# Two relational graph layers on 50000 nodes: scatters that wait by a table for the dense blocks under them, and one dense half block beside each pair of chunks

## The chip, the cores and the metric

One Trainium2 chip, one of its cores. The metric is the device time of one launch in microseconds; a kernel's figure is the median of its runs.

## What is computed

`x` is 50000 x 128, float32. There are 25000 edges, each with a source, a target and one of 16 relations. The sources are uniform; the targets are sorted, and are made as `50000 * u ** 2`, so they are dense at the low end. Two layers are run, and the result is added to `x` and normalised by row:

```python
def _rgcn_layer(h, src, dst, rel, basis, w_comp, loop_w, bias):
    W = jnp.einsum('rb,bio->rio', w_comp, basis)          # 8 bases
    seg = dst.astype(jnp.int32) * N_REL + rel.astype(jnp.int32)
    agg = jax.ops.segment_sum(h[src], seg, num_segments=N_ENT * N_REL)
    msg = jnp.einsum('nri,rio->no', agg.reshape(N_ENT, N_REL, -1), W)
    return jax.nn.relu(msg + h @ loop_w + bias)
h = layer(x, ...layer 1...); h = layer(h, ...layer 2...)
out = layernorm(x + h)
```

## The kernel before, in words

Layers are called 0 and 1 here, as in the code. Each has two kinds of work.

**The sparse side.** The edges are cut into 196 chunks of 128 (`CH`), worked on in 98 pairs (`PAIRS`). GpSimd's queue gathers the source rows of each chunk with an indirect DMA (L497) into `sums`, all 196 of a layer one after the other. For each pair, a `step_m` in every engine's list: ScalarE copies the rows (`stage_rows`, L830), TensorE transposes them (L1155), ScalarE splits them into two parts (`move_t`, L839 in layer 0, L841 in layer 1), VectorE makes the rest (`split_rows`, L621), TensorE multiplies with the 8 bases in two halves (`times_bases`, L1133, L1134, L1137), ScalarE and VectorE weigh the products with the edge's coefficients (`make_shares` L925, `messages` L641), TensorE transposes the messages (L1172, L1173), VectorE sums runs of equal targets (`scan`, L651), TensorE transposes back (L1160) and ScalarE copies the finished sums into the chunk's place (`move_run`, L845). The stages of one pair are spread over several steps; `LAG` is 4. GpSimd then adds each chunk's rows to the node table `nodes[l]` in DRAM (`scatter`, L469), in order, up to `SC` = 14 in flight. Scatters of a layer begin when all gathers of the layer were issued.

**The dense side** writes `h @ loop_w` (in layer 1 with the bias) into `nodes[l]` by blocks of 1024 rows, 48 of them and a rest. A block has two halves of 512 rows. A half is four transposes into `ps_x` (`node_t`, L1021), a copy to `xT` by ScalarE (`move_x`), four products into `ps_y` (`node_mm`, L1032, each in two passes), and a copy to `yout` (`move_y`: ScalarE in layer 0, L855; VectorE in layer 1, L698). `ps_x` and `ps_y` are one bank each, so a half's products wait for the copy of the half before. A *dense turn* is two blocks, four halves. SyncE's queue loads and stores the blocks (`move_block`, L356, L359), with two buffers each way.

**How they are mixed.** Layer 0 does turns 0 to 3 in the setup, layer 1 turns 0 to 7 alone, before its first pair (`DFIRST`). Then each pair of chunks has one whole turn beside it, two halves in front of the second half of the bases and two behind the messages' transposes, until the turns are used up: 20 pairs in layer 0, 16 in layer 1. The other 78 and 82 pairs have nothing beside them.

**What waits for what.** Ahead of the scatters of a layer GpSimd waits for all dense blocks (`y_out`, `y_total`), since a scatter adds to rows that the dense side writes. A dense block of layer 1 may be loaded once all scatters of layer 0 that touch it are done: SyncE loads a number from the table `need_i` (`rows_final`, the load has L335) and waits for `scat_done`. `need_i` is made in the setup by VectorE and TensorE from the first target of each chunk. The scatter of chunk 163 of layer 0 also gives SyncE leave to load layer 1's bases (`basis_room`). All gathers of layer 1 are behind all scatters of layer 0.

**The last stage** takes 39 blocks of 1280 rows and a rest: SyncE loads rows of `nodes[1]` (L394, gated by `rows_final`) and of `x` (L385), VectorE adds them (L777) and takes the statistics (L814), ScalarE normalises (L998), SyncE stores (L409). VectorE and ScalarE reach it after their last pair of layer 1.

Of the kernel before, what the change touches and what calls it, by code (L numbers as in the profile page):

```python
# [22 lines left out]
G = 2  # L23
# [15 lines left out]
DFIRST = (4, 8)  # L39
MIXED = tuple((DTURNS - d) // G for d in DFIRST)  # L40
# [23 lines left out]
ROOM = SMALL + 2 * FBUF  # L64
XLEAD = 11
# [3 lines left out]
def build_rgcn(nc, x, src, dst, rel, basis1, w_comp1, loop_w1, bias1,  # L69
               basis2, w_comp2, loop_w2, bias2, out):  # L70
    ctx = ExitStack()
    with ctx:
# [33 lines left out]
        need_i = sb("need_i", [1, NBLK + 1 + FN + 1], I32)  # L106
# [33 lines left out]
        bound_i = sums[:, CH - 45, 64:66].bitcast(I32)  # L140
        bound = sums[:, CH - 45, 66:68]
        need = sums[:, CH - 45, 68:70]
# [106 lines left out]
        def y_total(b, l):  # L249

            return 16 * (NBLK // NBUF + 2 * (b == 0)) * (l + 1)

# [44 lines left out]
        def _(sp):  # L297
# [40 lines left out]
            for l in range(2):  # L338
# [40 lines left out]
                sp.dma_start(nodes[l][mid:N, :], yout[0:TAIL, 0, TAILQ, :]).then_inc(y_out[0], 16)  # L379
# [44 lines left out]
        def _(pool):  # L424
# [11 lines left out]
            pool.iota(bound_i[:, 0:1], pattern=[[0, 1]], base=BLK, channel_multiplier=BLK).then_inc(iota_ok, 1)  # L436
            pool.wait_ge(iota_ok, 3)
            pool.iota(bound_i[:, 1:2], pattern=[[0, 1]], base=FBLK, channel_multiplier=FBLK).then_inc(iota_ok, 1)
# [35 lines left out]
            for l in range(2):  # L474
# [27 lines left out]
                for b in range(NBUF):  # L502
                    pool.wait_ge(y_out[b], y_total(b, l))
# [7 lines left out]
                with pool.If(unsorted > 0):  # L511
                    slow_scatters(l)
# [8 lines left out]
        def _(dve):  # L521
# [38 lines left out]
            dve.wait_ge(iota_ok, 4)  # L560
# [9 lines left out]
            nc.vector.tensor_copy(need_i[:, NBLK + 1:], ps_m[0:1, 2, 0:FN + 1]).then_inc(need_ok, 1)  # L570
# [85 lines left out]
            def slow_chunks(l):  # L656

                for b in range(NBUF):
                    dve.wait_ge(y_out[b], y_total(b, l))
# [27 lines left out]
            for l in range(2):  # L687
# [16 lines left out]
                def dense_1(t, u):  # L704
                    h = t * (2 * G) + (H + 2 * u)
                    if not (isinstance(t, int) and t == 0 and u == 0):
                        move_y(h - 1, (u + 1) % 2, Q)

                def dense_2(t, u):
                    h = t * (2 * G) + (H + 2 * u)  # L710
                    wait(dve, y_out[u], t * 16 + y_total(u, 0))
                    move_y(h, u, 0)

                def step_m(it, u, a_, m_, c_, dense=False, l=l, K=K):
                    t = it * G + (u + DFIRST[l])

                    if m_:
                        messages((u + 1) % 2, it * G + (K + u - 1), 0)
                    if dense:
                        dense_1(t, 0)  # L720
                    if a_:
                        split_rows(u % 2, it * G + (K + u))
                    if dense:
                        dense_2(t, 0)
                    if m_:
                        messages((u + 1) % 2, it * G + (K + u - 1), 1)
                    if dense:
                        dense_1(t, 1)
                    if c_:
                        scan(it * U + (2 * u - 4), u % 2, it * G + (K + u - 2), isinstance(it, int) and it * G + u == 2)  # L730

                    if dense:
                        dense_2(t, 1)

                if l:
                    split_basis(l)
                    dve.wait_ge(weights_in, 16 * 2)
                    for u in range(G):
                        dense_1(0, u)
                        dense_2(0, u)  # L740
                    with dve.Fori(1, DFIRST[1]) as t:
                        for u in range(G):
                            dense_1(t, u)
                            dense_2(t, u)
                for it in range(2):
                    for u in range(G):
                        step_m(it, u, True, it or u, it, l > 0)
                if l == 0:
                    dve.wait_ge(same_in[1], 2 * 16)
                with dve.Fori(2, MIXED[l]) as it:  # L750
                    for u in range(G):
                        step_m(it, u, True, True, True, l > 0)
                if l == 0:
                    dve.wait_ge(same_in[2], 3 * 16)
                else:
                    h = H + 2 * NBLK
                    move_y(h - 1, 1, Q)
                    dve.wait_ge(y_out[0], y_total(0, 1) - 32)
                    move_y(h, 0, 0)
                    move_y(h + 1, 0, Q, TAILQ - Q, TAIL)  # L760
                with dve.Fori(MIXED[l], TURNS) as it:
                    for u in range(G):
                        step_m(it, u, True, True, True)
# [60 lines left out]
        def _(act):  # L824
# [39 lines left out]
            for l in range(2):  # L864
# [5 lines left out]
                def dense_1(t, u, l=l, H=H):  # L870

                    h = t * (2 * G) + (H + 2 * u)
                    move_x(l, h, 0)
                    if l == 0 and not (isinstance(t, int) and t == 0 and u == 0):
                        move_y(h - 1, (u + 1) % 2, Q)

                def dense_2(t, u, l=l, H=H):
                    h = t * (2 * G) + (H + 2 * u)
                    move_x(l, h + 1, 1)
                    if l == 0:  # L880
                        wait(act, y_out[u], t * 16)
                        move_y(h, u % 2, 0)

                def step_m(it, u, next_, a_, d_, dense, b_=True, l=l, K=K, H=H):
# [3 lines left out]
                    t = it * G + (u + DFIRST[l])  # L888
# [13 lines left out]
                    if dense:  # L902
                        dense_1(t, 0)
                        dense_2(t, 0)
# [4 lines left out]
                    if dense:  # L909
                        dense_1(t, 1)  # L910
# [3 lines left out]
                    if dense:  # L914
                        dense_2(t, 1)
# [16 lines left out]
                def dense_turn(t):  # L932
                    for u in range(G):
                        dense_1(t, u)
                        dense_2(t, u)
# [22 lines left out]
                for it in range(2):  # L958
                    for u in range(G):
                        step_m(it, u, True, True, False, True, it > 0 or u > 0)  # L960
                if l == 0:
                    act.wait_ge(coef_ok, GROUPS)
                with act.Fori(2, MIXED[l]) as it:
                    for u in range(G):
                        step_m(it, u, True, True, True, True)
# [6 lines left out]
                if l == 0:  # L972
                    act.wait_ge(y_out[0], y_total(0, l) - 32)
                    move_y(h, 0, 0)
                    move_y(h + 1, 0, Q, TAILQ - Q, TAIL)
                with act.Fori(MIXED[l], TURNS - 1) as it:
                    for u in range(G):
                        step_m(it, u, True, True, True, False)
                for u in range(G):
                    step_m(TURNS - 1, u, u < G - 1, True, True, False)  # L980
                for m in range(LAG):
                    step_m(TURNS + m // G, m % G, False, False, True, False, m < 1)
# [31 lines left out]
        def _(pe):  # L1014
# [25 lines left out]
            def dense_1(l, t, u):  # L1040

                h = t * (2 * G) + (l * HALVES + 2 * u)
                node_t(h, u, 0, x_count=t * 16 + (16 + (y_total(u, 0) if l else 0)))
                if not (isinstance(t, int) and t == 0 and u == 0):
                    node_mm(l, h - 1, 1)

            def dense_2(l, t, u):
                h = t * (2 * G) + (l * HALVES + 2 * u)
                node_t(h + 1, u, Q)
                node_mm(l, h, 0)  # L1050

            def dense_turn(l, t):
                for u in range(G):
                    dense_1(l, t, u)
                    dense_2(l, t, u)
# [20 lines left out]
            def needs():  # L1076
                pe.wait_ge(vdone, 19)
# [154 lines left out]
```

## Time and profile before

| what | value |
|---|---|
| runs, median (lowest, highest) | 1442.2 us (1441.29, 1444.99), 3 runs |
| the profiled execution, its own time | 1443.47 us |
| its span, first to last instruction | 1441.7 us |
| mean granted TensorE clock | 0.924 |
| busy: TensorE, VectorE, GpSimd, ScalarE | 80%, 75%, 69%, 59% of the span |

The span is what the trace shows; the profiled execution's own time is beside it, and the runs were timed without a profile. PE is TensorE, PEld its weight loads, DVE VectorE, ACT ScalarE, POOL GpSimd, SP SyncE, and a q behind a name is that engine's queue. The shares are averages over stages that are bounded by different things, so they are to be read by stretch.

### The profile page before, as it was taken

Reading aid. Unit: us, or ns where it says so; the run is one execution under the profiler, and the core shown is the slowest. Engines: PE = TensorE matmul, PEld = TensorE weight load, DVE = VectorE, ACT = ScalarE, POOL = GpSimd, SP = SyncE. Lnnn points to the kernel's source line nnn. Section 1 sums busy time; section 2 is a strip of 40 time slices with the busy share of each in tenths; the row PEclk is TensorE's granted clock in tenths of the full one; section 3 lists DMA queues with packets and bytes.
Section 4 is the critical chain, followed back from the end, with each engine's and each line's share of the span. In section 5 each row is a group of like instructions: output and inputs, shape, how many; then the busy total and the mean of one; then the engine's idle time right before and its main releaser. Section 6 shows DMA issues by size and latency. Waiting matters only on the chain.

```text
span 1441.7 us, 33756 instructions
## 1 busy us (share of the span) xinstructions
PE 1160.5 (80%) x7260; PEld 996.5 (69%) x7260; DVE 1081.2 (75%) x3659; ACT 846.5 (59%) x2494; POOL 999.1 (69%) x800
## 2 busy tenths in 40 slices
PE   3789999999999999987788888999999999800000
PEld 3678888888888888876677777888888888700000
DVE  2524344379999999972355665999999999999886
ACT  1356666656565656542344443666666666589888
POOL 4766777768888888886777777788888888870000
PEclk9899999999999999999999999999999999955555
DMA  6798877743334334549877776444444444989996
GB/s 169 267 291 282 268 242 247 247 81 35 35 35 36 35 35 36 80 64 257 270 249 229 237 231 223 94 39 49 54 53 53 53 53 35 272 246 420 422 422 272
DMA packets 123757, 242.17 MB, mean 168 GB/s; under 512 B 18610, under 2 KB 76592, under 8 KB 123056
## 3 DMA queue, kind: packets, MB, share of 16 engines
q1 hardware_dynamic: 48368, 180.69, 33.5%
q0 software_dynamic: 69856, 57.85, 28.7%
q10 hardware_dynamic: 5488, 3.15, 0.8%
q8 instruction: 13, 0.21, 0.1%
q14 instruction: 32, 0.26, 0.1%
HBM read 137.06 MB, written 104.56 MB: 168 GB/s over the span
## 4 chain that ended last, share of the span: by engine, by line
PE 67%; DMA 11%; ACT 10%; DVE 6%; issue 3%; SPq 2%; ACTq 0%; DVEq 0%
PE ps_b L1133 14%; PE ps_b L1137 12%; PE ps_b L1134 12%; PE ps_y L1032 9%; ACT store L998 5%; PE ps_m L1173 5%; PE ps_m L1172 5%; DMA store<-nodes 5%; PE ps_x L1021 3%; DMA xin<-in_x 3%; PE ps_g L1155 3%; PE ps_g L1160 3%; DMA xin<-nodes 2%; DVE msg L641 2%; DVE yout L698 2%
## 5 line engine op out<-in xcount | busy, mean ns | idle before, releaser
L469 POOL DMA_INDIRECT nodes<-store,put_i x392 | 615.7, 1571 | 126.3 <-issue 101.1
L641 DVE SCALAR_TENSOR_TENSOR msg<-ps_b,coef_now,msg 128x128 f32<-128x128 f32 x1960 | 541.0, 342 | 88.7 <-ACT share L925 74.7
L925 ACT ACTIVATE share<-ps_b,coef_now 128x128 f32<-128x128 f32 x784 | 245.1, 364 | 366.8 <-PE ps_b L1137 359.6
L1133 PE MATMUL ps_b<-basis_hi,gT_hi 128*128 128x512 f32 x784 | 342.9, 437 | 0.2 <-DVE msg L641 0.2
L1134 PE MATMUL ps_b<-basis_lo,gT_hi 128*128 128x512 f32 x784 | 309.1, 394 | 0.0
L497 POOL DMA_INDIRECT store<-in_x,src_i x196 | 191.9, 979 | 93.8 <-issue 48.8
L1032 PE MATMUL ps_y<-loop_w,xT 128*128 128x128 f32 x1560 | 226.5, 291 | 30.4 <-DVE yout L698 18.3
L1137 PE MATMUL ps_b<-basis_hi,gT_lo 128*128 128x512 f32 x784 | 246.4, 395 | 0.0
L1032 PEld LDWEIGHTS ps_y<-loop_w,xT 128*128 128x128 f32 x1560 | 200.7, 201 | 53.0 <-issue 47.6
L497 POOL DMA_INDIRECT store<-nodes,src_i x196 | 185.5, 947 | 70.7 <-issue 59.5
L641 DVE SCALAR_TENSOR_TENSOR msg<-ps_b,coef_now,share 128x128 f32<-128x128 f32 x392 | 119.5, 346 | 111.9 <-ACT share L925 103.5
L1137 PEld LDWEIGHTS ps_b<-basis_hi,gT_lo 128*128 128x128 f32 x784 | 146.9, 187 | 35.3
L1133 PEld LDWEIGHTS ps_b<-basis_hi,gT_hi 128*128 128x128 f32 x784 | 147.0, 188 | 28.1 <-ACT share L925 1.9
L1134 PEld LDWEIGHTS ps_b<-basis_lo,gT_hi 128*128 128x128 f32 x784 | 148.1, 189 | 17.0
L1021 PE MATMUL ps_x<-ident,xin 128*128 128x128 f32 x780 | 129.7, 291 | 36.1 <-DMA xin<-nodes 11.0
L998 ACT ACTIVATE store<-store 128x128 f32<-128x128 f32 x391 | 155.5, 479 | 1.5 <-DVE store L803 1.5
L1172 PE MATMUL ps_m<-ident,msg 128*128 128x128 f32 x784 | 150.8, 274 | 4.2 <-DVE run L651 4.2
L1173 PE MATMUL ps_m<-ident,share 128*128 128x128 f32 x784 | 151.6, 275 | 0.0
L1172 PEld LDWEIGHTS ps_m<-ident,msg 128*128 128x128 f32 x784 | 133.0, 190 | 22.3 <-DVE msg L641 4.6
L651 DVE TENSOR_TENSOR_SCAN run<-store,run,ps_m 128x256 f32<-128x256 f32 (+1 forms) x194 | 143.7, 741 | 2.6 <-PE ps_m L1173 2.6
L698 DVE TENSOR_TENSOR yout<-ps_y,bias_b 128x512 f32<-128x512 f32 (+1 forms) x99 | 67.3, 681 | 87.2 <-PE ps_y L1032 86.1
L1021 PEld LDWEIGHTS ps_x<-ident,xin 128*128 128x128 f32 x780 | 92.6, 148 | 49.5 <-ACT xT L841 14.4
(93 smaller groups left out, 1274.5 us busy)
## 6 DMA issues: line engine op xcount, KB each, us to landing
nodes<-yout SPq DMA_DIRECT2D x96, 512.0 KB
store<-in_x SPq DMA_DIRECT2D x39, 640.0 KB, 16.4
store<-nodes SPq DMA_DIRECT2D x39, 640.0 KB, 15.4
out_rows<-store SPq DMA_DIRECT2D x39, 640.0 KB, 15.2
xin<-nodes SPq DMA_DIRECT2D x48, 512.0 KB
xin<-in_x SPq DMA_DIRECT2D x47, 512.0 KB
nodes<-store,put_i POOLq DMA_INDIRECT x392, 3.3
store<-same_d POOLq DMA_DIRECT2D x5, 1152.0 KB, 7.9
```

The lines of the kernel that those rows point to most:

```text
L469: pool.indirect_dma_start(out=nodes[l][:, :], out_offset=bass.IndirectOffsetOnAxis(ap=put_i[:, c:c + 1], axis=0), in_=sums[:, c, :], in_of ...
L497: pool.indirect_dma_start(out=sums[:, c, :], out_offset=None, in_=table[:, :], in_offset=bass.IndirectOffsetOnAxis(ap=src_i[:, c:c + 1], a ...
L641: i = nc.vector.scalar_tensor_tensor(out=o, in0=y, scalar=cf, in1=sofar, op0=ALU.mult, op1=ALU.add)
L925: i = nc.scalar.activation(share[:, s, half, j, :], ps_b[half][:, j, NB // 2 - 1, :], ACT.Copy, scale=coef_now[:, s, j * NB + b:j * NB + b ...
L998: ins = nc.scalar.activation(f_x(k)[0:rows, i, :], f_rows(k)[0:rows, i, :], ACT.Identity, bias=f["o"][0:rows, i:i + 1], scale=f["r"][0:row ...
L1021: i = nc.tensor.transpose(ps_x[:, q * P:(q + 1) * P], xin[:, b, j + q, :], ident[:, :])
L1032: i = nc.tensor.matmul(ps_y[:, q * D:(q + 1) * D], xT[:, s, q * P:(q + 1) * P], loop_w[:, :], start=True, stop=True)
L1133: nc.tensor.matmul(o[j], gT_hi[:, s, j, :], hi, start=True, stop=False)
L1134: nc.tensor.matmul(o[j], gT_hi[:, s, j, :], lo, start=False, stop=False)
L1137: i = nc.tensor.matmul(o[j], gT_lo[:, s, j, :], hi, start=False, stop=True)
L1172: nc.tensor.matmul(ps_m[:, j, :], msg[:, s, j, :], ident[:, :], start=True, stop=False)
L1173: i = nc.tensor.matmul(ps_m[:, j, :], share[:, s, 1, j, :], ident[:, :], start=False, stop=True)
```

## The change

Four things are changed, in all engines' lists at once.

1. `dense_1` and `dense_2` become `dense_half(t, i)`, i from 0 to 3, and a `step_m` takes one half, not four. Four steps in a row make `mixed(q)`, with turn q + `DFIRST[l]`. In each half the products of the half before follow the transposes of this one. Layer 0 has 80 mixed pairs, layer 1 has 56.
2. `DFIRST` goes from (4, 8) to (4, 10): layer 1 does ten turns before its first pair.
3. The wait for all dense blocks ahead of the scatters is replaced by `dense_under(l, c)` at every 14th scatter: GpSimd loads a count from a new part of `need_i` and waits for it on both `y_out`; the last group of a layer waits for all.
4. The table: one more iota, one comparison, one copy and one product in the setup. `y_out[1]` now counts one of the two stores of the rest block, so that both semaphores have the same total.

```diff
-DFIRST = (4, 8)
-MIXED = tuple((DTURNS - d) // G for d in DFIRST)
+DFIRST = (4, 10)
+MIXED = tuple(DTURNS - d for d in DFIRST)
...
+BOUNDS = (BLK, FBLK, 2 * BLK)
...
@@ gpsimd
+            def dense_under(l, c):
+
+                if c + SC < CH:
+                    n = pool.value_load(need_i[0:1, NBLK + FN + 2 + c // SC:NBLK + FN + 3 + c // SC],
+                                        min_val=16, max_val=y_total(0))
+                    if l:
+                        n = n + y_total(0)
+                else:
+                    n = y_total(l)
+                for b in range(NBUF):
+                    pool.wait_ge(y_out[b], n)
+                pool.nop(nofuse=True)
+
             def scatter(l, c):
+                if c % SC == 0:
+                    dense_under(l, c)
...
-                for b in range(NBUF):
-                    pool.wait_ge(y_out[b], y_total(b, l))
+                    pool.wait_ge(need_ok, 1)
@@ vector
+            step(nc.vector.tensor_scalar(begun, ps_b[1][:, 1, :, :].rearrange("p a d -> p (a d)")[:, 0:CH],
+                                         bound[:, 2:3], 16.0, ALU.is_ge, ALU.mult))
...
+            nc.vector.tensor_copy(need_i[:, NBLK + FN + 2:], ps_m[0:1, 3, 0:CH // SC - 1]).then_inc(need_ok, 1)
...
+                def dense_half(t, i):
+
+                    j = (i - 1) % 4
+                    if i or not isinstance(t, int) or t:
+                        if j % 2 == 0:
+                            wait(dve, y_out[j // 2], t * 16 + y_total(0))
+                        move_y(t * 4 + (H + i - 1), j // 2, j % 2 * Q)
...
                     if a_:
                         split_rows(u % 2, it * G + (K + u))
                     if dense:
-                        dense_2(t, 0)
+                        dense_half(*dense)
                     if m_:
                         messages((u + 1) % 2, it * G + (K + u - 1), 1)
-                    if dense:
-                        dense_1(t, 1)
                     if c_:
                         scan(it * U + (2 * u - 4), u % 2, it * G + (K + u - 2), isinstance(it, int) and it * G + u == 2)
-
-                    if dense:
-                        dense_2(t, 1)
@@ scalar
+                def dense_half(t, i, l=l, H=H):
+
+                    h = t * 4 + (H + i)
+                    j = (i - 1) % 4
+                    move_x(l, h, i % 2)
+                    if l == 0 and (i or not isinstance(t, int) or t):
+                        if j % 2 == 0:
+                            wait(act, y_out[j // 2], t * 16)
+                        move_y(h - 1, j // 2, j % 2 * Q)
...
                     if dense:
-                        dense_1(t, 0)
-                        dense_2(t, 0)
+                        dense_half(*dense)
                     if b_:
                         make_shares((u + 1) % 2, k - 1, 1)
                     if a_:
                         set_coef(l, p, u % 2, k)
-                    if dense:
-                        dense_1(t, 1)
...
+                def mixed(q, first=False):
+                    for i in range(4):
+                        step_m(q * 2 + i // 2, i % 2, True, True, not first, (q + DFIRST[l], i), not first or i > 0)
@@ tensor
+            def dense_half(l, t, i):
+
+                h = t * 4 + (l * HALVES + i)
+                loaded = t * 16 + (16 + (x_total(i // 2, 0) if l else 0))
+                node_t(h, i // 2, i % 2 * Q, x_count=loaded if i % 2 == 0 else None)
+                if i or not isinstance(t, int) or t:
+                    node_mm(l, h - 1, (i + 1) % 2)
...
+                ins = nc.tensor.matmul(ps_m[0:1, 3, 0:CH // SC - 1], ones_c, begun[:, SC::SC], start=True, stop=True)
...
                     if dense:
-                        dense_1(l, t, 0)
-                        dense_2(l, t, 0)
+                        dense_half(l, *dense)
                     if b_:
                         times_bases(k - 1, 1 - s, 1)
...
-                    if dense:
-                        dense_1(l, t, 1)
-                        dense_2(l, t, 1)
...
+                mixed(0, True)
+                with pe.Fori(1, MIXED[l]) as q:
+                    mixed(q)
```

## Rows read from the trace of the kernel before

**Rows 1.** The page, chain of work that ended last: share of the span by engine.

```profile
PE 67%; DMA 11%; ACT 10%; DVE 6%; issue 3%; SPq 2%; ACTq 0%; DVEq 0%
```

**Rows 2.** Busy us of each engine by stretch, then granted clock, DMA share, GB/s.

```profile
core 0: us, PE busy (x) PEld busy (x) DVE busy (x) ACT busy (x) POOL busy (x), PEclk, DMA share, GB/s
340.00:600.00 260.00, 260.00 (x1468) 221.29 (x1467) 256.39 (x857) 153.21 (x549) 217.57 (x140) 1.00 0.42 41
1280.00:1290.00 10.00, 0.00 (x0) 0.00 (x0) 10.00 (x50) 10.00 (x28) 8.48 (x6) 0.50 1.08 347
1300.00:1400.00 100.00, 0.00 (x0) 0.00 (x0) 88.86 (x419) 90.09 (x245) 0.00 (x0) 0.50 1.02 422
```

**Rows 3.** Timeline, TensorE, pairs alone: start us, us, instruction.

```profile
449.76 0.49 PE L1133 MATMUL ps_b<-basis_hi,gT_hi 128*128 128x512 f32 x1
...
454.03 0.49 PE L1133 MATMUL ps_b<-basis_hi,gT_hi 128*128 128x512 f32 x1
```

**Rows 4.** Timeline, TensorE, a mixed pair of layer 0.

```profile
199.80 0.48 PE L1133 MATMUL ps_b<-basis_hi,gT_hi 128*128 128x512 f32 x1
...
202.18 0.60 PE L1021 MATMUL ps_x<-ident,xin 128*128 128x128 f32 x4
...
203.51 0.60 PE L1021 MATMUL ps_x<-ident,xin 128*128 128x128 f32 x4
...
204.44 1.13 PE L1032 MATMUL ps_y<-loop_w,xT 128*128 128x128 f32 x8 [0.33 <-ACT yout L855]
...
210.52 0.48 PE L1133 MATMUL ps_b<-basis_hi,gT_hi 128*128 128x512 f32 x1
```

**Rows 5.** Timeline, TensorE, a mixed pair of layer 1.

```profile
801.80 0.48 PE L1133 MATMUL ps_b<-basis_hi,gT_hi 128*128 128x512 f32 x1
...
810.00 0.60 PE L1021 MATMUL ps_x<-ident,xin 128*128 128x128 f32 x4
...
811.38 0.65 PE L1021 MATMUL ps_x<-ident,xin 128*128 128x128 f32 x4
...
813.39 0.48 PE L1133 MATMUL ps_b<-basis_hi,gT_hi 128*128 128x512 f32 x1
```

**Rows 6.** GpSimd: gathers and scatters (min/median/max ns, first and last start), waits (us, times).

```profile
L497 POOL DMA_INDIRECT store<-in_x,src_i x196: 946/952/1726, 9.3 to 292.9; - x196
...
L469 POOL DMA_INDIRECT nodes<-store,put_i x392: 1542/1551/2287, 301.0 to 1290.5; - x196
...
POOL store L497 <- DMA store<-in_x,src_i: 38.2, 39, 4.6
...
POOL nodes L469 <- DMA nodes<-yout: 7.2, 1, 7.2
```

**Rows 7.** ScalarE's and VectorE's copy of a dense half: group with mean ns, timeline.

```profile
L855 ACT COPY yout<-ps_y 128x512 f32<-128x512 f32 x44 | 26.4, 599 | 15.5 <-PE ps_y L1032 15.2 <-issue 0.3
...
800.09 0.68 DVE L698 TENSOR_TENSOR yout<-ps_y,bias_b 128x512 f32<-128x512 f32 x1
```

**Rows 8.** Timeline, TensorE, where stages begin and end in both layers.

```profile
72.96 0.41 PE L1155 MATMUL ps_g<-ident,stage 128*128 128x128 f32 x2 [2.76 <-ACT stage L830]
...
291.20 0.60 PE L1021 MATMUL ps_x<-ident,xin 128*128 128x128 f32 x4
...
637.49 1.06 PE L1021 MATMUL ps_x<-ident,xin 128*128 128x128 f32 x4
...
712.94 0.38 PE L1155 MATMUL ps_g<-ident,stage 128*128 128x128 f32 x2
...
894.28 0.60 PE L1021 MATMUL ps_x<-ident,xin 128*128 128x128 f32 x4
```

**Rows 9.** Timeline, the beginning of the last stage beside scatters.

```profile
1267.53 2.80 ACT L998 ACTIVATE store<-store 128x128 f32<-128x128 f32 x7 [1.10 <-DVE store L803]
...
1271.41 1.48 DVE L777 SCALAR_TENSOR_TENSOR store<-store 128x1280 f32<-128x1280 f32 x1
...
1272.52 1.79 POOL L469 DMA_INDIRECT nodes<-store,put_i  x1 [0.31 <-issue]
```

**Rows 10.** SyncE's loads of a number from the table (min/median/max ns).

```profile
L335 SPq TENSOR_LOAD <-need_i x89: 262/433/1006, 584.3 to 1413.9; - x89
```

More of the change, by code:

```diff
@@ L378, in _ @@
                              yout[:, 0, 0:TAILQ, :]).then_inc(y_out[0], 16)
-                sp.dma_start(nodes[l][mid:N, :], yout[0:TAIL, 0, TAILQ, :]).then_inc(y_out[0], 16)
+                sp.dma_start(nodes[l][mid:N, :], yout[0:TAIL, 0, TAILQ, :]).then_inc(y_out[1], 16)
             def load_x(k):
@@ L511, in _ @@
                 with pool.If(unsorted > 0):
+                    for b in range(NBUF):
+                        pool.wait_ge(y_out[b], y_total(l))
                     slow_scatters(l)
@@ L658, in slow_chunks @@
                 for b in range(NBUF):
[L659 removed]
+                    dve.wait_ge(y_out[b], y_total(l))
                 dve.wait_ge(slow_mask, 3 * l + 3)
@@ L702, in move_y, with step_m @@
                     i.then_inc(y_moved, 1)
[L704 to L715, printed above, removed]
+                def dense_half(t, i):
[4 more added lines that the diff above has]
+                        move_y(t * 4 + (H + i - 1), j // 2, j % 2 * Q)
+                def step_m(it, u, a_, m_, c_, dense=None, l=l, K=K):
                     if m_:
                         messages((u + 1) % 2, it * G + (K + u - 1), 0)
-                    if dense:
-                        dense_1(t, 0)
                     if a_:
@@ L868, in _, with step_m @@
                     act.wait_ge(weights_in, 16 * 2)
[L870 to L884, printed above, removed]
+                def dense_half(t, i, l=l, H=H):
[6 more added lines that the diff above has]
+                        move_y(h - 1, j // 2, j % 2 * Q)
+                def step_m(it, u, next_, a_, d_, dense=None, b_=True, l=l, K=K, H=H):
                     p = it * G + u
                     k = it * G + (K + u)
-                    t = it * G + (u + DFIRST[l])
                     if b_:
@@ L932, in dense_turn, with mixed @@
                 def dense_turn(t):
-                    for u in range(G):
-                        dense_1(t, u)
-                        dense_2(t, u)
+                    for i in range(4):
+                        dense_half(t, i)
+                def mixed(q, first=False):
+                    for i in range(4):
+                        step_m(q * 2 + i // 2, i % 2, True, True, not first, (q + DFIRST[l], i), not first or i > 0)
                 if l == 0:
@@ L957, in _ @@
                     act.wait_ge(coef_ok, 1)
[L958 to L960 removed]
+                mixed(0, True)
                 if l == 0:
                     act.wait_ge(coef_ok, GROUPS)
[L963 to L965 removed]
+                with act.Fori(1, MIXED[l]) as q:
+                    mixed(q)
                 h = H + 2 * NBLK
@@ L1038, in node_mm @@
                 i.then_inc(y_made, 1)
[L1040 to L1050, printed above, removed]
+            def dense_half(l, t, i):
[4 more added lines that the diff above has]
+                    node_mm(l, h - 1, (i + 1) % 2)
             def dense_turn(l, t):
-                for u in range(G):
-                    dense_1(l, t, u)
-                    dense_2(l, t, u)
+                for i in range(4):
+                    dense_half(l, t, i)
             def table_t(k, s, a):
@@ L1188, in _, with mixed @@
                 pe.wait_ge(basis_ok, l + 1)
-                for it in range(2):
-                    for u in range(G):
-                        step_m(it, u, True, it or u, it, False, True)
-                with pe.Fori(2, MIXED[l]) as it:
-                    for u in range(G):
-                        step_m(it, u, True, True, True, True, True)
+                def mixed(q, first=False):
+                    for i in range(4):
+                        step_m(q * 2 + i // 2, i % 2, True, not first or i > 0, not first or i > 1, not first,
+                               (q + DFIRST[l], i))
+                mixed(0, True)
+                with pe.Fori(1, MIXED[l]) as q:
+                    mixed(q)
                 h = H + 2 * NBLK
-                node_t(h, 0, 0, x_count=y_total(0, l))
+                node_t(h, 0, 0, x_count=x_total(0, l))
                 node_mm(l, h - 1, 1)
```

81 lines of the change are left out of this document (38 added, 43 removed).

## The prediction

> **What bounds the kernel now.** First the chain of waits [rows 1]: TensorE (PE) holds 67% of it, DMA 11%, ScalarE 10%; GpSimd (POOL) does not appear, though it is busy for most of the span. Then the busy time by stretch [rows 2]: in 340 to 600, where only pairs of chunks are worked on, PE is busy 260.0 of 260 us and VectorE (DVE) 256.4, with PE's granted clock at 1.00, the upper of its two levels. In 1300 to 1400 no engine is full, and the DMA engines are (share 1.02, 422 GB/s). So there are two bounds one after the other: PE until the last pair of layer 1, then the DMAs of the last stage.
>
> Then PE's timeline. A pair alone takes 454.03 - 449.76 = 4.27 us [rows 3]. A pair with four dense halves takes 210.52 - 199.80 = 10.72 us in layer 0 [rows 4], 813.39 - 801.80 = 11.59 us in layer 1 [rows 5]. A half that waits for nothing (four transposes, four products) takes 203.51 - 202.18 = 1.33 us in layer 0 and 811.38 - 810.00 = 1.38 us in layer 1. Four of them and a pair make 9.6 and 9.8 us, so 1.1 and 1.8 us of each mixed pair are PE waiting. It waits because two halves stand back to back: the second's products want ps_y, which ScalarE has not yet copied out ([rows 4], 0.33 us).
>
> POOL is a second chain beside this one. Its 196 gathers of layer 0 run until the last one's start at 292.9; it waits once in the whole span, 7.2 us, for dense rows; its scatters begin at 301.0, 1.55 us each [rows 6], and the last of layer 1 starts at 1290.5 and ends at 1292.1.
>
> **The change, part by part.** (1) *One half to a pair.* Layer 0 has 20 mixed pairs with 4 halves each now, 80 with one then; the halves are the same 80. Between a half's transposes and its products there is then a whole pair, so ps_x and ps_y are copied out long before PE wants them. The copies cost ScalarE two of 0.60 us per half in layer 0; in layer 1 DVE takes one, 0.68 us [rows 7]. The 260 us of [rows 2] are 61 pairs, so ScalarE's load becomes 153.2 / 61 + 1.2 = 3.7 us and DVE's in layer 1 256.4 / 61 + 0.7 = 4.9 us, against PE's 4.27 + 1.33 = 5.60 and 5.65. Hence I take the halves at their price without a wait, that is at the row nearest to the new order, a half whose predecessor is a pair; the other end is what a half costs now, (10.72 - 4.27) / 4 = 1.61 and (11.59 - 4.27) / 4 = 1.83.
>
> Layer 0, from the first transpose of a pair to the end of the mixed part [rows 8]: 291.20 - 72.96 = 218.2 us. The same work at the new price: 20 x 4.27, less 4.8 for the first pairs (an estimate: the first lacks bases and messages, the second the messages), + 80 x 1.33 = 187.0. **Saved: 31.2.** That includes some early waits of the dense halves for xin, which a half as much loaded queue should not show.
>
> (2) *Layer 1 does ten turns alone, not eight.* Now eight take 712.94 - 637.49 = 75.4 us, 9.4 each, and the mixed part 894.28 - 712.94 = 181.3, together 256.8. Then: 75.4 + 2 x 9.4 + (16 x 4.27 - 4.8) + 56 x 1.38 = 235.0. **Saved: 21.8.** The turns alone wait for SyncE's loads; I leave their price as it is. They start some 31 us earlier, under the last scatters of layer 0; block 19, the last of them, needs about chunk 196 x sqrt(20 / 48.8) = 125 of the scatters (the targets grow as the square of the edge's place), which by 609 us are far past it.
>
> (3) *Scatters wait by the table.* Gained at most the 7.2 us, once. Without it (1) would be impossible: dense rows of layer 0 now end near 520 us, those scatters would start there. Is a group late? Group j (14 chunks) needs dense turn 24.4 x ((j + 1) / 14)^2. Turn T of layer 0 ends near 73 + 22.4 x (T - 3) us; group 6 (needs 7 turns, there at 140 + a store) is issued after 286 + 84 x 1.85 = 441 (1.55 and the gap of 0.3 ahead of each, [rows 9]), group 12 (22 turns, 476 + a store) after 597. Layer 1 has ten turns done beforehand. No wait. Nor do the scatters overtake the sums: a scattered pair costs 3.7 us, a mixed one 5.6, but POOL starts 36 pairs behind; pair 80 is summed near 545 and scattered near 582.
>
> (4) *What POOL is given.* 13 times a layer it loads a table value, waits on both y_out and passes a nop. No such load on POOL is in the trace; SyncE's loads of the same tensor take 0.26 to 1.01 us, median 0.43 [rows 10]. I take 26 x 0.43 = 11.3 us, bounds 6.8 and 26. All of it lies on POOL's chain. The single wait for need_ok stands behind all gathers and was met long before. One more iota, VectorE compare, copy and tiny product in the setup lie under gathers and the first dense turns: under 1 us on PE's side, which I count as nothing; without that cover they would cost it.
>
> (5) *Less dense traffic under the gathers.* Gathers of layer 0 waited 38.2 us in 39 pieces for earlier gathers; 0.3 of each piece is the usual gap, so 26.5 can vanish [rows 6]. Many fall in the setup, which does not change: I take 9, bounds 0 and 26.5. POOL's end: 1292.1 - 7.2 + 11.3 - 9 + 3 = **1290**; the 3 is for slower scatters under the last stage, next.
>
> (6) *The last stage* began at 1267.5 [rows 9]; now at 1267.5 - 31.2 - 21.8 = 1214.5. It then lies beside scatters for 75.7 us instead of 24.6. Beside them the DMAs move 347 GB/s, of which some 41 are the scatters' [rows 2], so the stage gets 306 of 422 and loses 27.5% of each such microsecond: 51.1 x 0.275 = 14.1. Scatters grow there from 1.55 to 1.79 us, one in each block of 4 us: 0.24 x 51 / 4 = 3.
>
> **The sum** against the profiled execution: 1441.7 - 31.2 - 21.8 + 14.1 = 1402.8 of span; its own time is 1.8 above its span and 1.3 above the median of the runs (1443.5 against 1442.2), so 1403. I assume nothing is late next that isn't named: the last stage's rows need the scatters of their blocks, and near 1215 us those are past chunk 150 (1290 less 40 scatters), while the seven loads made ahead need 196 x sqrt(7 / 39) = 83.
>
> [...] The row first: in the last stage a scatter that starts under VectorE's 1.48 us sum of two stored tensors takes 1.79 us [rows 9]. [...]
>
> **Rivals.**
> *A, the waits stay.* If a lone half keeps half of its present surplus, PE saves 29 and the end is 1421; with all of it (1.61 and 1.83), 5 us saved, 1438. For: the surplus is there now. Against: its rows name copies of the half just before. Chance 0.12.
> *B, POOL pays more.* A load of 1.0 us with 0.3 around it makes 34 us, POOL's end 1313. Chunk 163 of layer 0, whose scatter gives SyncE leave to load basis2, then comes up to 10 us too late for PE (285 + 163 x 1.85 + 11 x 1.3 + a load, against 606): 43 saved, 18 given back to the overlap, 1417. Chance 0.06.
> *C, the full lock.* Were a scatter held for all of a block's 1.48 us sum and not for 0.24 of it, 19 blocks beside scatters would cost POOL 19 x 1.24 = 24 us more, 7 given back, 1410. [...] Chance 0.03, since one row of each block is against it.
> *D, slower: ScalarE falls behind in the mixed pair.* Its in-order list has the half's copies between the run copy and the second shares, in 136 pairs, not 36. If that made PE wait once a pair, it hurts from 0.39 us a pair on (53 / 136); at 0.7 us, a little over the two stalls of 0.33 us now, PE ends 42 later than now, the overlap's loss of 7 falls away, 1477. Against: 1.9 of ScalarE's 5.6 us are free. Chance 0.05.
> *E, the table asks for too much,* so that scatters of layer 0 wait for all dense rows, near 525: 220 us more on POOL, over 1600. The code counts 2048-row steps up to the next group's first target, so I give 0.02.
>
> **The numbers.** My forecast has 0.72, with 1393 to 1415 its own range: below, gather waits gone and loads at 0.26 bring POOL to 1268 and the end to 1395, and halves of 1.33 in layer 1 two more. With A's milder part, B and C, 1393 to 1432 leaves out less than 0.2. About 0.3% (4.3 us) is what a measurement of this kernel can tell from no change. Faster 0.90: forecast, B, C, most of A. Same 0.03: A's far end. Slower 0.07: D and E.
>
> **What would show it.** PE between mixed pairs 5.6 to 5.7 us apart with no idle named on L1021 or L1032; mixed part of layer 0 ending near 520, layer 1's pairs starting near 700 and ending near 1205; POOL without a wait for nodes<-yout, thirteen longer gaps a layer of 0.7 to 1.3 us; last scatter near 1290; the first normalisation near 1215. Wrong if mixed pairs exceed 5.97 us, if a scatter waits for yout, or if the last stage, starting early, is held by scatters for over 25 us.

## The result and the profile after

The changed kernel takes 1372.6 us (median of 4 runs, 1371.55 to 1373.47) against 1443.6 us for the kernel before in the same comparison: a ratio of 0.9508, 95% interval 0.9489 to 0.9527. The forecast was 1403 with a range of 1393 to 1432, so the sign was right and the size was not: 71 us were gained, not 39.

The stages first. Timeline of the changed kernel, TensorE; L1158 is the first transpose of a pair (L1155 before), L1029 a dense half's transposes (L1021 before). They answer to [rows 8].

```profile
69.97 0.41 PE L1158 MATMUL ps_g<-ident,stage 128*128 128x128 f32 x2 [1.12 <-ACT stage L848]
...
503.27 0.60 PE L1029 MATMUL ps_x<-ident,xin 128*128 128x128 f32 x4
...
593.58 0.63 PE L1029 MATMUL ps_x<-ident,xin 128*128 128x128 f32 x4
...
683.59 0.38 PE L1158 MATMUL ps_g<-ident,stage 128*128 128x128 f32 x2
...
982.29 0.60 PE L1029 MATMUL ps_x<-ident,xin 128*128 128x128 f32 x4
...
1165.04 0.38 PE L1158 MATMUL ps_g<-ident,stage 128*128 128x128 f32 x2
```

Set against [rows 8] and [rows 9] they give the account. The last stage's first normalisation now starts at 1183.94 (shown further down).

| stretch | before | after | saved | forecast |
|---|---|---|---|---|
| setup, to the first pair of layer 0 | 73.0 | 70.0 | 3.0 | 0 |
| layer 0, to the first dense half of layer 1 | 564.5 | 523.6 | 40.9 | 31.2 |
| layer 1, to the first normalisation | 630.0 | 590.4 | 39.7 | 21.8 |
| last stage | 174.2 | 186.4 | -12.2 | -14.1 |
| span | 1441.7 | 1370.3 | 71.4 | 38.9 |

The 3.0 us of the setup are a shift and no gain. The first dense half of layer 0 waits for its rows right behind the first transposes, and starts when it did before (timeline, TensorE; the changed kernel, then the kernel before):

```profile
73.54 1.11 PE L1029 MATMUL ps_x<-ident,xin 128*128 128x128 f32 x4 [3.16 <-DMA xin<-in_x]
```

```profile
73.39 1.11 PE L1021 MATMUL ps_x<-ident,xin 128*128 128x128 f32 x4
```

Now a mixed pair of the changed kernel, which answers to [rows 4]:

```profile
298.94 0.38 PE L1158 MATMUL ps_g<-ident,stage 128*128 128x128 f32 x2
299.16 0.38 PE L1163 MATMUL ps_g<-ident,run 128*128 128x128 f32 x2
299.38 0.60 PE L1029 MATMUL ps_x<-ident,xin 128*128 128x128 f32 x4
299.82 1.06 PE L1040 MATMUL ps_y<-loop_w,xT 128*128 128x128 f32 x8
300.63 0.48 PE L1137 MATMUL ps_b<-basis_hi,gT_hi 128*128 128x512 f32 x1
...
302.09 0.38 PE L1174 MATMUL ps_m<-ident,msg 128*128 128x128 f32 x2
...
302.89 0.48 PE L1137 MATMUL ps_b<-basis_hi,gT_hi 128*128 128x512 f32 x1
...
304.36 0.38 PE L1158 MATMUL ps_g<-ident,stage 128*128 128x128 f32 x2
```

No row names an idle time: the waits of [rows 4] for `yout` are gone. The period is 304.36 - 298.94 = 5.42 us, and so it stays from the fourth pair of each layer on (5.41 or 5.42), where 5.60 and 5.65 were forecast. The number to look at is what is left without the half. Second half of the bases 300.63 to 302.09, messages to 302.89, first half of the bases to 304.36: 1.46 + 0.80 + 1.47. With the two short transposes (0.21, and 0.15 when bases follow them) a pair sums up to 4.09 us. [Rows 3] have it at 4.27.

GpSimd in the changed kernel: gathers and scatters (min/median/max ns, first and last start), its wait for dense rows, and the new loads.

```profile
L518 POOL DMA_INDIRECT store<-in_x,src_i x196: 947/952/2936, 10.2 to 282.7; - x196
...
L490 POOL DMA_INDIRECT nodes<-store,put_i x392: 1544/1552/2499, 283.9 to 1273.2; - x196
...
POOL nodes L490 <- DMA nodes<-yout: 0.3, 1, 0.3
...
L468 POOLq TENSOR_LOAD <-need_i x26: 283/292/677, 280.8 to 1194.7; - x26
```

Gathers end 10 us earlier than in [rows 6] (forecast 9), the wait of 7.2 us is gone, and the first of the 26 loads is at 280.8, under a gather that runs from 279.9 to 281.1. The last scatter starts at 1273.2, not 1290.5.

The last stage of the changed kernel begins here (timeline, ScalarE):

```profile
1183.94 2.80 ACT L1006 ACTIVATE store<-store 128x128 f32<-128x128 f32 x7 [1.09 <-DVE store L821]
```

Its busy times by stretch, columns as in [rows 2]:

```profile
1185.00:1225.00 40.00, 0.00 (x0) 0.00 (x0) 40.00 (x193) 40.00 (x112) 33.83 (x21) 0.50 1.02 315
1225.00:1275.00 50.00, 0.00 (x0) 0.00 (x0) 35.81 (x171) 38.09 (x103) 42.47 (x25) 0.50 1.11 360
1275.00:1340.00 65.00, 0.00 (x0) 0.00 (x0) 54.02 (x255) 53.30 (x144) 0.00 (x0) 0.50 1.03 416
```

Two of SyncE's stores of finished blocks, with five between them (timeline, SyncE's queue):

```profile
1231.90 1.70 SPq L414 DMA_DIRECT2D out_rows<-store  x1
...
1267.91 1.71 SPq L414 DMA_DIRECT2D out_rows<-store  x1
```

And a late scatter (timeline, GpSimd):

```profile
1263.07 1.96 POOL L490 DMA_INDIRECT nodes<-store,put_i  x1 [0.30 <-issue]
```

The stage now lies beside scatters for 91 us. Until 1225 it doesn't suffer: VectorE and ScalarE are full (40.0 of 40), since the first blocks were loaded ahead. Then a block takes (1267.91 - 1231.90) / 6 = 6.0 us, and after the scatters 4.65.

### The profile page after: what moved, and what is told of

The parts are those of the page before. It is cut to its first block, busy times and chain, and to the rows that moved or that the text cites. A ratio compares the mean times of both kernels' runs of the same rounds, so it can differ in the third digit from the quotient of the medians.

```text
span 1370.3 us, 33709 instructions
## 1 busy us (share of the span) xinstructions
PE 1108.6 (81%) x7262; PEld 977.1 (71%) x7262; DVE 1081.2 (79%) x3661; ACT 834.8 (61%) x2494; POOL 1004.3 (73%) x801
## 4 chain that ended last, share of the span: by engine, by line
PE 69%; DMA 15%; POOL 6%; issue 4%; ACT 2%; DVE 2%; SPq 2%; POOLq 0%; DVEq 0%; ACTq 0%
PE ps_b L1137 12%; PE ps_b L1138 12%; PE ps_b L1141 12%; PE ps_y L1040 11%; POOL nodes L490 6%; DMA nodes<-store,put_i 6%; PE ps_m L1175 6%; PE ps_m L1174 6%; PE ps_x L1029 5%; DMA xin<-nodes 3%; PE ps_g L1158 3%; PE ps_g L1163 3%; DMA store<-nodes 3%; ACT store L1006 2%; DMA xin<-in_x 1%
## 5 line engine op out<-in xcount | busy, mean ns | idle before, releaser
L1141 PE MATMUL ps_b<-basis_hi,gT_lo 128*128 128x512 f32 x784 | 242.8, 391 | 0.0
L1040 PE MATMUL ps_y<-loop_w,xT 128*128 128x128 f32 x1560 | 214.5, 282 | 12.8 <-DVE yout L723 9.5
L1040 PEld LDWEIGHTS ps_y<-loop_w,xT 128*128 128x128 f32 x1560 | 194.9, 196 | 20.7 <-issue 17.6
L1029 PE MATMUL ps_x<-ident,xin 128*128 128x128 f32 x780 | 123.8, 283 | 24.1 <-DMA xin<-nodes 16.7
L666 DVE SCALAR_TENSOR_TENSOR msg<-ps_b,coef_now,share 128x128 f32<-128x128 f32 x392 | 118.6, 344 | 17.9 <-ACT share L933 14.1
L1175 PEld LDWEIGHTS ps_m<-ident,share 128*128 128x128 f32 x784 | 118.9, 192 | 0.0
```

The lines of the kernel that those rows point to most:

```text
L666: i = nc.vector.scalar_tensor_tensor(out=o, in0=y, scalar=cf, in1=sofar, op0=ALU.mult, op1=ALU.add)
L1029: i = nc.tensor.transpose(ps_x[:, q * P:(q + 1) * P], xin[:, b, j + q, :], ident[:, :])
L1040: i = nc.tensor.matmul(ps_y[:, q * D:(q + 1) * D], xT[:, s, q * P:(q + 1) * P], loop_w[:, :], start=True, stop=True)
L1141: i = nc.tensor.matmul(o[j], gT_lo[:, s, j, :], hi, start=False, stop=True)
L1175: i = nc.tensor.matmul(ps_m[:, j, :], share[:, s, 1, j, :], ident[:, :], start=False, stop=True)
```

## The experiments

Two things were open: why TensorE saved 84 us and not 53, and whether the forecast's other terms hold.

**Could VectorE be the bound of a pair alone?** Both engines show as busy all the time there. A *base step* is VectorE's instruction that adds one base's share to the messages. `e4_vector_lighter` makes one of them narrower, 32 of 128 columns, and leaves the other columns of that base out of the messages:

```diff
                         sofar = share[:, s, 0, j, :] if b == 0 else o
+                        if b == 1:
+                            o, y, sofar = o[:, 0:32], y[:, 0:32], sofar[:, 0:32]
```

> The changed kernel with one of VectorE's eight base steps (b = 1, two instructions a pair) on 32 of 128 columns; the other 96 columns of that base's share are left out of the messages. TensorE's work is the same. Theory, that in a pair alone VectorE is the bound and TensorE's own price is 4.16 us, though both show as busy all the time: pairs alone go from 4.22 and 4.34 to 4.1 to 4.2 us, mixed pairs stay 5.41, the last pair of layer 1 comes 4 to 8 us earlier. Rival, that 4.25 us is TensorE's own: both stay as they are.

Pairs alone went from 4.22 and 4.27 in turn (layer 0) and 4.22 and 4.34 (layer 1) to 4.21 on average in both, the mixed ones stayed at 5.41, the last pair of layer 1 came 4.7 us earlier, and the time was 1368.0 us (one run). So VectorE was in the way, but the row didn't yet say where TensorE's own price lies. `e7_vector_far_lighter` narrows all base steps but the first:

```diff
+                        if b > 0:
+                            o, y, sofar = o[:, 0:32], y[:, 0:32], sofar[:, 0:32]
```

> The changed kernel with seven of VectorE's eight base steps (all but b = 0) on 32 of 128 columns, so 96 columns of those bases are left out of the messages; TensorE's and ScalarE's work is the same. e4 took one step's width and pairs alone went from 4.28 to 4.21 us. From the timeline of a mixed pair of the changed kernel TensorE's pieces without the half sum up to 1.47 + 0.21 + 0.15 + 1.46 + 0.80 = 4.09 us. Theory, that 4.09 is TensorE's own price of a pair and the rest up to 4.28 its wait for VectorE: pairs alone 4.08 to 4.12 us apart, mixed pairs still 5.41. Rival, that 4.21 is TensorE's own and the half costs 1.20: pairs alone stay at 4.21, mixed at 5.41.

Its timeline, TensorE, two pairs alone (L1160 is the first transpose there), and its busy times in 1000 to 1150:

```profile
1061.38 0.38 PE L1160 MATMUL ps_g<-ident,stage 128*128 128x128 f32 x2
...
1065.50 0.38 PE L1160 MATMUL ps_g<-ident,stage 128*128 128x128 f32 x2
```

```profile
1000.00:1150.00 150.00, 150.00 (x880) 129.38 (x879) 129.31 (x512) 99.07 (x331) 125.31 (x82) 1.00 0.50 76
```

The same stretch of the changed kernel:

```profile
1000.00:1150.00 150.00, 150.00 (x842) 126.77 (x842) 146.83 (x492) 94.70 (x316) 125.61 (x81) 1.00 0.48 63
```

Pairs are 4.11 us apart (4.08 to 4.12 all through), and mixed ones still 5.41. PE's busy time is 150.00 of 150 in both, with 880 instructions in one and 842 in the other: this row couldn't show the wait. The rival, 4.21 as TensorE's own, is out. The last pair of layer 1 came 9.2 us earlier, at a time of 1364.1 us (one run).

The wait stands in one place, between the last transposes of the messages and the next pair's first bases. The changed kernel, a pair alone, then e7 (timeline, TensorE):

```profile
1069.18 0.39 PE L1175 MATMUL ps_m<-ident,share 128*128 128x128 f32 x2
1069.53 0.49 PE L1137 MATMUL ps_b<-basis_hi,gT_hi 128*128 128x512 f32 x1
```

```profile
1063.88 0.39 PE L1177 MATMUL ps_m<-ident,share 128*128 128x128 f32 x2
1064.02 0.48 PE L1139 MATMUL ps_b<-basis_hi,gT_hi 128*128 128x512 f32 x1
```

From start to start these are 0.35 us (0.25 and 0.35 in turn) and 0.14 us; in the mixed pair it is 0.14 too (302.75 to 302.89). The differences, 0.11 and 0.21, are the 4.22 and 4.34 us less 4.11 to within 0.02. The rows name no idle time there.

**What does it matter that the halves stand apart?** `e8_halves_side_by_side` keeps the table, the turns and the number of mixed steps, and gives two halves to every second one:

```diff
-step_m(..., (q + DFIRST[l], i), ...)
+step_m(..., [(q + DFIRST[l], i - 1), (q + DFIRST[l], i)] if i % 2 else None, ...)
...
-                        dense_half(*dense)
+                        for x_ in dense:
+                            dense_half(*x_)
```

> The changed kernel with the dense halves two and two: of each four mixed steps the second and fourth take two halves back to back, the first and third none; table, waits and number of turns are the same. Theory, that back to back the second half's transposes and products wait for the copies of the first (0.5 to 0.65 us of TensorE a couple in the kernel before): two steps go from 10.83 us to 11.3 to 11.6, over 68 couples 32 to 50 us of TensorE, time 1395 to 1412. Rival, that the gain is only from having more pairs beside dense work, so that VectorE's wait is covered: two steps stay within 0.1 us of 10.83, or cost the 0.19 of the uncovered pair, time under 1385.

Its timeline in layer 1, TensorE, two steps:

```profile
801.24 0.38 PE L1160 MATMUL ps_g<-ident,stage 128*128 128x128 f32 x2
...
805.62 0.38 PE L1160 MATMUL ps_g<-ident,stage 128*128 128x128 f32 x2
...
806.05 0.60 PE L1031 MATMUL ps_x<-ident,xin 128*128 128x128 f32 x4
...
808.20 0.66 PE L1031 MATMUL ps_x<-ident,xin 128*128 128x128 f32 x4 [0.65 <-ACT xT L860]
809.29 1.13 PE L1042 MATMUL ps_y<-loop_w,xT 128*128 128x128 f32 x8 [0.44 <-DVE yout L723]
...
813.94 0.38 PE L1160 MATMUL ps_g<-ident,stage 128*128 128x128 f32 x2
```

The second half waits for both copies of the first. Two steps take 12.7 us in layer 1 and 11.8 in layer 0, against 10.83. That is more than either reading gave, the time is 1454.3 us (one run, outside the theory's 1395 to 1412), and it lies above the kernel before. The table, the turns alone and the number of mixed steps are those of the changed kernel, so its gain hangs on the halves standing apart.

It doesn't follow that couples lose wherever they stand. The couple here takes 810.18 - 806.05 = 4.13 us. In the kernel before, in the pair of [rows 5], the couple at the same place, behind the pair's short transposes, took 3.92 us (803.71 to 807.63), and the one behind the messages 3.39. ScalarE has the pair's own copies ahead of the couple's first `xT` at that place. Couples at the cheaper place were not run.

**The wait by the table, alone.** `e2_table_alone` is the kernel before with the table and `dense_under`, and four halves to a pair as before.

```diff
+                if c % SC == 0:
+                    dense_under(l, c)
...
-                for b in range(NBUF):
-                    pool.wait_ge(y_out[b], y_total(b, l))
```

> The kernel before with the table and dense_under alone; its mixed pairs keep four halves and layer 1 its eight turns. Theory, that the gain is TensorE's and the wait by the table only makes it possible: scatters of layer 0 begin near 293.8 and not at 301.0, the last one near 1283, TensorE's stages stay where they were, and the time falls by 1 to 3 us (1441). Rival, that scatters and their waits carry the gain: 15 us or more less.

A ratio of 0.9995 (0.9981 to 1.0009), 1438.3 against 1439.6 us: no difference. Its scatters, though, begin at 289.5, and the last one starts at 1275.7, 15 us earlier than in [rows 6] and 7 earlier than the theory had it:

```profile
L490 POOL DMA_INDIRECT nodes<-store,put_i x392: 1542/1551/2485, 289.5 to 1275.7; - x196
```

GpSimd's chain was not the bound of the kernel before. `e3_wait_for_all` is the other side, the changed kernel with the old wait:

```diff
-                    dense_under(l, c)
+                    if c == 0:
+                        for b in range(NBUF):
+                            pool.wait_ge(y_out[b], y_total(l))
```

> The changed kernel with the old wait: no scatter of a layer before all dense blocks are stored. Theory: dense rows of layer 0 end near 510, so layer 0's scatters start there and not at 284, layer 1's gathers at some 880 and not 655, and its scatters wait once more for the dense half blocks; the time is 1560 to 1620. Rival, that the dense wait was never the obstacle to spreading the halves, because the sums are late anyway: under 1420.

It takes 1638.4 us (one run), 18 more than the theory's upper end. Its waits (us, times, longest) show two, 229 in layer 0 and 71 in layer 1:

```profile
POOL nodes L493 <- DMA nodes<-yout: 300.4, 2, 229.2
```

The table is worth nothing by itself, and the spreading costs 266 us without it.

**The loads of the table.** `e10_four_loads` puts each of them four times:

```diff
+                    for _ in range(4):
                         n = pool.value_load(need_i[0:1, ...], ...)
```

> The changed kernel with the table's value loaded four times, not once, ahead of each of the 26 groups (4 x 0.29 us, under the 1.55 us of a scatter). Theory, that GpSimd's queue runs ahead of the descriptor work and takes the loads under it: the gap ahead of a group's first scatter stays 0.30 us, the last scatter starts within 2 us of 1273, time 1371 to 1374. Rival, that loads lie on GpSimd's chain: 26 x 3 x 0.29 = 23 us more until the last scatter (1296), time 1375 to 1381.

104 loads, and the gap ahead of a group's first scatter stays at 0.30 us, but for the first scatter of layer 0, which comes 1.30 after the last gather:

```profile
286.22 1.64 POOL L491 DMA_INDIRECT nodes<-store,put_i  x1 [1.30 <-ACT store L864]
```

The last scatter starts at 1275.8, 2.6 us later, of which 1.3 were there when the gathers ended; the time is 1374.8 us (one run). That misses the theory's bounds by 0.6 us for the one and 0.8 for the other. The time lies just under the rival's 1375 and decides nothing, as single runs of the changed kernel reached 1374.8 too; the last scatter is 20 us from the rival's 1296, and that decides. The forecast's 11.3 us for 26 loads were not paid.

**Turns alone in layer 1.** `e1_eight_alone`, `e5_seven_alone` and `e6_six_alone` change one number:

```diff
-DFIRST = (4, 10)
+DFIRST = (4, 8)        # (4, 7), (4, 6)
```

> The changed kernel with DFIRST (4, 8): layer 1 does eight turns before its first pair, not ten, and 64 mixed pairs. Theory, that a turn alone costs 9.4 us and one in mixed pairs 4 x 1.16 = 4.6 us, because TensorE alone waits for its loads and beside pairs does not: TensorE's last pair of layer 1 ends 2 x 4.8 = 9.5 us earlier than 1165 (near 1155), mixed pairs stay 5.41 us apart, and the time falls by three quarters of that, near 1365. Rival, that the turns alone fill time in which the pairs could not start, since the gathers of layer 1 begin at 655: the first pair of layer 1 starts no earlier than now (687) or the pairs then wait for gathers, and the time stays at 1372.

> The changed kernel with DFIRST (4, 7). From e1_eight_alone: the first pair of layer 1 starts at 663.5 with eight turns alone, gathers of layer 1 begin at 653, and from the first pair to the last TensorE needs 492 us with 64 mixed pairs. With seven turns the first pair could start at 654 and must wait for its gathers until some 657; the rest takes 492 + 4 x 1.16 = 497. Theory: last pair near 1153, 2 us before e1's, time 1364, hardly to be told from e1. Rival, that the gathers do not limit: last pair near 1150, time 1361.

> The changed kernel with DFIRST (4, 6). Same reckoning: the turns alone end near 645, the first pair waits for its gathers until some 657, and the rest takes 492 + 8 x 1.16 = 501. Theory, that the gathers of layer 1 are late next once TensorE comes earlier: last pair near 1158, later than with eight turns, time 1366 to 1369. Rival, that every turn taken from the stage alone gains: last pair near 1146, time 1358.

| turns alone | first pair of layer 1 | last pair | time | ratio to before (interval) |
|---|---|---|---|---|
| 10 (changed kernel) | 683.6 | 1165.0 | 1372.6 | 0.9508 (0.9489 to 0.9527) |
| 8 | 663.5 | 1155.5 | 1365.6 | 0.9487 (0.9457 to 0.9517) |
| 7 | 659.0 | 1154.6 | 1366.8 | 0.9503 (0.9486 to 0.9519) |
| 6 | 660.3 | 1160.5 | 1367.3 | 0.9498 (0.9480 to 0.9515) |

The expectation of `e1_eight_alone` has the changed kernel's first pair at 687; the row there is that of its second pair. Eight turns gave TensorE the 9.5 us that were expected. With seven the first pair comes 4.5 us earlier and waits 2.8 us for ScalarE's copy of its gathered rows, with six it waits 11.3 us, as the gathers of layer 1 start at 653 to 656; each further half beside pairs then only lengthens what follows. The times of the last three can't be told apart. Ten and eight were run once more on one chip:

> The changed kernel itself, to stand beside the next one on the same chip: a ratio to the kernel before of 0.951, the last pair of layer 1 near 1165.

> The changed kernel with DFIRST (4, 8) as in e1_eight_alone. Theory, that its 9.5 us of TensorE are worth three quarters of that in time: 7 us less than e11_changed_again, a ratio near 0.946. Rival, that e1's 1365.6 against 1372.6 was a difference of chips: the two within 2 us.

1371.9 us, ratio 0.9526 (0.9509 to 0.9542), against 1366.3 us, 0.9481 (0.9465 to 0.9498). The intervals don't meet: the version with eight is 5.6 us faster than the changed kernel, less than the 7 expected. Its last pair came at 1158.7 against 1164.8, so TensorE gained 6.0 us in these two profiles, not 9.5.

**What holds the last stage beside scatters?** `e9_late_scatters_out` leaves out the last 36 scatters of layer 1, so rows of the highest targets lack their messages:

```diff
+                if l and c >= 160:
+                    r = SLOW + c - 160
+                    pool.dma_start(nodes[0][r:r + 1, :], sums[0:1, c, :]).then_inc(put[c % SC], 16)
+                    return
```

> The changed kernel without the last 36 of the 196 scatters of layer 1 (chunks 160 to 195; in place of each a store of one row of 512 bytes), so that output rows of the highest targets lack their messages. In the changed kernel the last stage begins at 1184 and runs beside scatters until 1275; its blocks come 3.97 us apart at first, 6.0 us apart from 1225 on, and 4.65 apart once the scatters have ended. Theory, that this is the scatters' share of the DMA engines: real scatters end near 1201, no block is 6.0 us apart, all after the preloaded ones at 4.65 or less, and the time is 11 to 16 us less than 1372 (1356 to 1361). Rival, that the stage is held by something else between 1225 and 1275, such as SyncE's list or x loads: blocks stay 6.0 apart there, time above 1367.

1358.7 us (one run). Its busy times in the stretch where the changed kernel had 6.0 us a block:

```profile
1225.00:1275.00 50.00, 0.00 (x0) 0.00 (x0) 47.51 (x226) 47.77 (x132) 0.97 (x2) 0.50 1.02 421
```

The DMAs move 421 GB/s of the stage's own instead of 360 shared with scatters, and blocks are 3.97 us apart until 1254, then mostly 4.6 to 4.8 (4.5 to 5.2 in all). Leaving the scatters out also takes away the stage's waits for finished scatters, but in the changed kernel these are small: SyncE's loads of `nodes[1]` waited for them 2.3 us in all between 1190 and 1280. So what the earlier start of the stage gives back is lost to the scatters on the DMA engines, as the forecast had it.

## Why the prediction was right or wrong

**Part (1), one half to a pair: right in mechanism, and the step that failed is in its price.** "A pair alone takes 4.27 us" was read as TensorE's price because PE is busy 260.0 of 260 in [rows 2], and each mixed pair was built from it. It is the price of the pair where VectorE (256.4 of 260) holds TensorE back a little each time. TensorE's own is 4.11 (e7). Beside a half VectorE has room, so the pair falls to that: 5.41 measured, 4.11 + 1.30, where 5.60 and 5.65 were forecast. Of the difference 0.16 is the pair's; the half's term was nearly right, 1.30 against 1.33 and 1.38.

Over 80 and 56 pairs the difference is 28.6 us. The ten turns alone gave 4.2 more than forecast (below) and the setup's shift 3.0, while the start of layer 0 took 5.3 more: the 80 mixed pairs took 503.27 - 69.97 = 433.3 us and not 80 x 5.41 less 4.8, which is 428.0. The forecast had hoped that these early waits for `xin` would go; one of them is the 3.16 us above. Together 28.6 + 4.2 + 3.0 - 5.3 = 30.5, and TensorE's stages were off by 83.6 - 53.0 = 30.6.

The profile of the kernel before had a sign of it, though not in its busy times. The pairs of [rows 3] are 4.22 and 4.27 us apart in turn, while the work is the same in each. The start of the pair's bases at 454.03 comes 0.28 us behind that of the row before it (timeline, TensorE), where 0.14 was enough in e7:

```profile
453.75 0.39 PE L1173 MATMUL ps_m<-ident,share 128*128 128x128 f32 x2
```

The share of weight loads (PEld) shows it only faintly. It is 221.3 of 260 = 85% in [rows 2], and 109.6 of 122 = 90% between 172 and 294 in the changed kernel, where halves stand beside the pairs:

```profile
172.00:294.00 122.00, 122.00 (x813) 109.64 (x812) 94.73 (x316) 78.12 (x248) 93.34 (x95) 1.00 0.50 150
```

The Trainium skill (Trainium Kernel Development and Optimization, "Performance Expectations") calls matmul busy time a bad metric for how close a kernel is to roofline, and weight-load busy time a good one, since matmuls are pipelined. The trace bears out the first: PE is at 100% with the wait and without it. For the second, 85% against 90% is mostly the different mix of work. Between pairs alone in the changed kernel and in e7 the share is 126.8 against 129.4 of 150, or 84.5% against 86.3%, while the number of PE instructions in the same stretch, 842 against 880, shows the wait in full.

**Rival A** was priced on the wrong side: it had the half costlier than forecast. That the pair might be cheaper was not among the cases, and so the range ended at 1393.

**Part (2), ten turns alone: right in kind, 4.2 us too dear.** 683.59 - 593.58 = 90.0 us against 94.2 forecast, so 9.0 us a turn and not 9.4; why was not followed. That eight would be better follows from the forecast's own numbers (9.4 alone, 4 x 1.38 = 5.5 beside pairs), but was not drawn.

**Part (3), no wait behind the table: right,** 0.3 us in all, the usual gap. That the change needs it is shown by e3, that it gains nothing by itself by e2.

**Part (4), 11.3 us for loads: wrong,** they were taken while a gather or scatter was running. On the end it weighs little.

**Part (5), gathers 9 us shorter: 10 measured,** though e2, which has the old dense traffic, ended them 5 us earlier as well; so half of it may be the run.

**Part (6): 14.1 us given back were forecast for 51 us of overlap, 12.2 measured for 67.** Price per microsecond and length were both off and nearly cancel, which is luck. The 27.5% were read from 1280 to 1290 in [rows 2], where VectorE and ScalarE are busy 10.00 of 10 and set the pace, so 347 GB/s was not what the DMAs could give. Measured, the first eleven blocks, 3.97 us apart, lose nothing, and the later ones lose 6.0 - 4.65 = 1.35 of 6.0, or 22%.

**Rivals B, D, E** did not come. **C, the full lock:** until 1230 every second scatter takes 1.80 to 1.81 us, as before; from 1239 on, where the DMAs are the bound, every third takes 1.95 to 1.99. One took 2.50 (at 1232.6). So a sum cost a scatter 0.24 to 0.44 us, and once 0.95, but not 1.48; scatters ended at 1275.

## What to carry to other kernels

An engine that shows 100% busy beside another at 98% may be held by that other: make the second lighter by a few columns in a kernel that only serves for this and see whether the period moves, before its period is taken as a price. Work that is all TensorE's is cheapest where the other engine is the bound (here 5.41 - 4.25 = 1.16 us for a half that takes TensorE 1.30), and one piece to a step, so that each copy out of a single PSUM bank has a whole step to finish. A table that lets a consumer wait for just what it needs may gain nothing itself and still be what makes such an order possible.

## What the runs showed of the hardware

Loads of a register on GpSimd's queue cost its chain nothing here while gathers and scatters were running: with 26 loads as with 104, of 0.29 us each, the gap between two scatters stayed at 0.30 us (changed kernel and `e10_four_loads`). Only the first group of layer 0, at a branch, showed 1.0 us more with four loads.

TensorE's busy time read 150.00 of 150 us for pairs 4.28 us apart and for pairs 4.11 us apart (changed kernel and `e7_vector_far_lighter`).
